# Batch attention: maxima reduced over 16 score blocks at once, and another order of the matmuls in a half unit

**Trace summary.** The page is one execution under the profiler, slowest core; times in us unless marked ns, Lnnn a source line. Parts: engine busy times, 40 slices in busy tenths (PEclk is TensorE's granted clock), DMA queues, the critical chain, the costliest instruction groups (busy, mean ns, idle before and its releaser), DMA issues. The chain is left out here.

```text
span 1734.9 us, 41972 instructions
## 1 busy us (share of the span) xinstructions
PE 1435.8 (83%) x14758; PEld 1112.4 (64%) x14759; DVE 1244.1 (72%) x2603; ACT 886.2 (51%) x1437; POOL 1031.9 (59%) x746
## 2 busy tenths in 40 slices
PE   7768999999999999994499947888988449999980
PEld 5545666666666666652399946666666349999970
DVE  5569999999999999994466637777777453333328
ACT  7728888888888888883144412222222124444430
POOL 7626888888888888888344414445554444444440
PEclk9959999999999999997699969888888679999995
DMA  7963333333333333211633221111110022222218
GB/s 230 295 176 83 80 82 82 82 81 81 80 81 81 83 88 86 68 26 35 189 96 96 71 77 61 62 61 62 61 60 25 26 57 68 65 67 66 62 55 290
DMA packets 113329, 155.19 MB, mean 89 GB/s; under 512 B 18080, under 2 KB 84896, under 8 KB 108576
## 3 DMA queue, kind: packets, MB, share of 16 engines
q1 hardware_dynamic: 88352, 115.03, 24.3%
q0 software_dynamic: 13600, 28.45, 5.0%
q10 hardware_dynamic: 11232, 9.73, 1.7%
HBM read 95.33 MB, written 57.82 MB: 88 GB/s over the span
## 5 line engine op out<-in xcount | busy, mean ns | idle before, releaser
L920 ACT ACTIVATE Ex<-pB 128x512 f32<-128x512 f32 x512 | 514.8, 1082 | 84.8 <-PE pB L730 80.3
L961 POOL TENSOR_TENSOR V<-Ex,R 128x4096 f32<-128x4096 f32 x64 | 474.3, 7411 | 98.1 <-DVE R L840 98.0
L818 DVE TENSOR_REDUCE mg<-pA 128x128 f32<-128x1024 f32 x256 | 297.6, 1204 | 4.2 <-PE pA L713 3.9
L834 DVE TENSOR_REDUCE Z<-Ex 128x64 f32<-128x2048 f32 x128 | 290.7, 2273 | 4.6 <-ACT Ex L920 4.5
L730 PEld LDWEIGHTS pB<-qk 72*128 72x128 bf16 x2048 | 157.8, 97 | 122.6 <-issue 1.5
L725 PE MATMUL pB<-mh,identb 128*128 128x512 bf16 x512 | 196.9, 385 | 36.2 <-ACT Ex L920 35.4
L1112 POOL DMA_INDIRECT y_d<-x1yb,x1xb x136 | 130.6, 960 | 151.2 <-issue 79.6
L730 PE MATMUL pB<-qk 72*128 72x128 bf16 x2048 | 198.9, 219 | 0.0
L725 PE MATMUL pB<-ml,identb 128*128 128x512 bf16 x512 | 194.1, 379 | 0.0
L740 PE MATMUL pO<-V,Vh 128*8 128x128 f32 x4096 | 161.4, 278 | 12.6 <-POOL V L961 12.5
L713 PE MATMUL pA<-qk 72*128 72x128 bf16 x2048 | 162.8, 224 | 8.7 <-DVE mg L818 4.9
(11 more groups left out here) (232 smaller groups left out, 2469.9 us busy)
## 6 DMA issues: line engine op xcount, KB each, us to landing
qk<-qs_d SPq DMA_DIRECT2D x96, 192.0 KB
qk<-ks_d SPq DMA_DIRECT2D x96, 192.0 KB
x1xb<-xs_d SPq DMA_DIRECT2D x136, 64.5 KB
f_ye<-y_d SPq DMA_DIRECT2D x16, 512.0 KB, 4.8
qs_d<-parts SPq DMA_DIRECT2D x16, 384.0 KB, 2.8
ks_d<-parts SPq DMA_DIRECT2D x16, 384.0 KB, 3.1
x0xb<-xs_d SPq DMA_DIRECT2D x72, 64.5 KB
xn_d<-xn SPq DMA_DIRECT2D x16, 258.0 KB, 3.2
```

The source lines that it names most:

```text
L818: dve.tensor_reduce(mg[:, :, g], pA[:, g % 2, :, :].rearrange("p b q -> p q b"), AX.X, ALU.max).then_inc(b_red, 1)
L834: dve.tensor_reduce(Z[:, q], Ex[:, j, q, :], AX.X, ALU.add).then_inc(b_sum, 1)
L920: act.activation(Ex[:, j, :, BG * g:BG * (g + 1)].rearrange("p q b -> p b q"), pB[:, g % 2, :, :], ACT.Exp).then_inc(b_exp, 1)
L961: pool.tensor_tensor(En[:, j % 2, :, :].rearrange("p b q -> p q b"), Ex[:, j, :, :], R[:, j % 2, :].unsqueeze(2).broadcast_to([P, P, B]), ...
```

**Timings so far.**

| what | value |
|---|---|
| time, median of 3 | 1738.22 us (1737.65 to 1742.57) |
| profiled execution: its own time / its span | 1736.86 / 1734.9 us |
| 240 to 400 us of the span: PE, DVE, ACT, POOL busy | 150.70, 158.97, 130.07, 134.59 of 160 us |
| granted TensorE clock there | 1.00 |
| 200 to 600 us: half units (nm reductions) | 38, so 10.53 us each |
| one operation, mean, whole span: maxima of 1024, sum Z of 2048, R, exponential | 1.204, 2.273, 0.953, 1.082 us |
| starts of the first reduction of pA in two half units in a row | 302.90 and 313.46 us |
| 200 to 600 us: exponentials of ScalarE's idle time ended by PE; PE's idle time ended by ScalarE | 49.3 us; 21.3 us in 38 waits |

**Computes.**

```python
B, S, DM, NH = 32, 256, 128, 16          # dk = 8
Q = (x @ Wq.T + bq).reshape(B, S, H, dk)
K = (x @ Wk.T + bk).reshape(B, S, H, dk)
V = (x @ Wv.T + bv).reshape(B, S, H, dk)
scores = jnp.einsum('bqhd,bkhd->hbqk', Q, K)
attn = jax.nn.softmax(scores, axis=1)    # over b
heads = jnp.einsum('hbqk,bkhd->bqhd', attn, V).reshape(B, S, dm)
...
```

**Patch.** The reduction of pA takes 16 blocks (2048 elements a partition) instead of 8, and pA holds one such group instead of two of 8; the groups of a half unit go from four to two, and mg from four columns to two. PE's order in one half unit goes from four times (8 products for maxima, 2 groups of scores, V's products for 2 groups) to two times (2 groups of scores, 16 products for maxima, 2 groups of scores, V's products for 4 groups).

```diff
-            GM = 2 * BG
+            GM = 4 * BG
...
-            pA = pb("pA", [P, 2, GM, P], ph)
+            pA = pb("pA", [P, GM, P], ph)
...
-                    if not isinstance(n, int) or n >= 2:
-                        pe.wait_ge(b_red, n - 1)
+                    if not isinstance(n, int) or n >= 1:
+                        pe.wait_ge(b_red, n)
...
-                        for g in range(0, NBG, 2):
-                            s1(g // 2)
+                        for g in range(0, NBG, NBG // NM):
                             if g == 0:
                                 pe.wait_ge(b_m, u + 1)
                             s2_group(NBG * u + g, s, j, g)
                             s2_group(NBG * u + g + 1, s, j, g + 1)
+                            s1(g // (NBG // NM))
+                            s2_group(NBG * u + g + 2, s, j, g + 2)
+                            s2_group(NBG * u + g + 3, s, j, g + 3)
                             if pv:
                                 pv_waits(u - 3, pv_h, pv_s, pv_j, g)
-                                pv_group(pv_s, pv_j, g)
-                                pv_group(pv_s, pv_j, g + 1)
+                                for m in range(g, g + NBG // NM):
+                                    pv_group(pv_s, pv_j, m)
...
                         if more:
                             group_max(u + 2, 1)
-                            group_max(u + 2, 2)
-                            group_max(u + 2, 3)
                             unit_max(u + 2, (j + 2) % 4)
```

More of the change, by code:

```diff
@@ L707, in s1_group @@
                 def s1_group(n, s, qh, kc, g):
-                    if not isinstance(n, int) or n >= 2:
-                        pe.wait_ge(b_red, n - 1)
+                    if not isinstance(n, int) or n >= 1:
+                        pe.wait_ge(b_red, n)
                     for c in range(GM):
                         tok = (GM * g + c) * P
-                        ins = nc.tensor.matmul(pA[:, g % 2, c, :],
+                        ins = nc.tensor.matmul(pA[:, c, :],
                                                qk[:, s, 1, kc * HT + tok:kc * HT + tok + P],
@@ L817, in group_max @@
                         dve.wait_ge(b_nm, u)
-                    dve.tensor_reduce(mg[:, :, g], pA[:, g % 2, :, :].rearrange("p b q -> p q b"),
+                    dve.tensor_reduce(mg[:, :, g], pA[:].rearrange("p b q -> p q b"),
                                       AX.X, ALU.max).then_inc(b_red, 1)
```

**Estimate beforehand.** VectorE was the bound; its saving of 26 to 32 us would become waiting, as a loop through PE takes 10.57 us a half unit against 10.56. With some 2 us more for filling the pipeline: 1740 us, between 1724 and 1753.

**Outcome.** About level: a run takes 0.3% more time than it did.

The changed kernel took 1742.34 us (median of 25, 1738.74 to 1747.05) against 1737.65 us (median of 25, 1734.15 to 1742.57): a ratio of 1.003, 95% interval 1.0022 to 1.0037. That is 4.7 us slower, where 1740 was predicted. The single profiled execution is above all 25 (1750.94 us, span 1749.0), and a part of that lies ahead of the batch attention and behind it; so stretches of the attention are compared here, not spans.

What follows compares the result with a forecast made beforehand.

Steps and rivals of the forecast that it cites:

- The loop becomes the limit: Steady half unit: loop through PE, 5.82 us plus 4.75 us, takes 10.57 us against 10.56, so VectorE's gain becomes a wait.
- VectorE's own work falls by 0.4 to 0.5 us: VectorE, each half unit: two wide reductions replace four and nm reads half as much; 26 to 32 us in all.
- The strongest way to the faster side: PE reaches the first filling earlier than added up; VectorE's own 10.1 us is the period, about 1712 us; faster: chance 0.30.
- Filling the pipeline costs some 2 us once: Start of the attention: filling the pipeline costs some 2 us more, paid once.
- The way to slower: Steady half unit: the two equal paths add their jitter, 0.15 us a half unit, 1750 us; slower: chance 0.29.

**Why the prediction was right, and where its sizes were off.**

**The main cause.** The wide reduction does take about 0.4 us a half unit off VectorE, the bound engine, but the new order of the matmuls puts the filling of the single maxima buffer behind a score group that waits for the last exponential, which waits for the rounding of the maxima, which waits for the maxima themselves. That loop takes back most of the gain in the steady part and costs time at the start. The run that shows it changed one line: with the rounding moved behind the last exponential, and nothing else, the changed kernel went from 1742.3 to 1718.7 us, its half unit from 10.49 to 10.16 us, its start from 59.8 to 54.0 us.

**The loop becomes the limit: right.** I added up 5.82 us from the second reduction through the loop to the first of the next half unit, and 4.75 us of PE's work from there to the next second one, 10.57 us in all, against 10.56 us of before. Measured were 5.84 us for the first part (310.61 to 316.45) and 4.62 to 4.65 us for the second, 10.490 us on average. V's products of four groups took 0.99 us by their starts (311.88 to 312.87), where I had doubled 0.56 us; that is the 0.13 us. In the first part VectorE's own work is as long as the loop (5.83 us when the loop was cut), as I had said; the loss is all in the second, where VectorE alone needs 4.33 us.

**VectorE's own work falls by 0.4 to 0.5 us: right, at the low end.** Where VectorE waited for nothing, the period was 10.16 us, 0.40 us below 10.56. The strongest way to the faster side named about 1712 us for VectorE at 10.1 us; when the loop was really cut, the kernel took 1718.7 us. Of the 0.40 us the change kept 0.07, 4.1 us in 58 half units.

**Filling the pipeline costs some 2 us once: far too small.** This is the term that was mis-sized, and I had put it down without a working; it was 11.0 us in the profiled execution. The medians leave less: 4.7 us slower in all and 4.1 us gained in the steady part make some 8.8 us, an estimate, for the start and all else. Two things make up the 11.0 us. With one buffer of 16 blocks, filling and reduction take turns for the first two half units, at the low clock: 4.9 us. With these two half units made in halves as before, the kernel took 1737.4 us, 4.9 less. Then, as long as there are no V's products to fill the gaps, the loop leaves PE idle for 0.55 and 1.41 us in a half unit, the granted clock falls back to 0.50 behind these waits, and the next filling takes 1.70 us by its starts instead of 0.90: 6.1 us with the waits themselves. How they divide between waits and clock was not measured. With the rounding moved behind the last exponential the clock never fell back and 5.8 us of the start were gone. The order of the matmuls alone, with narrow reductions and two buffers, had a steady period of 10.56 us as before and was 5.1 us slower, 4.7 us of it at the start. I had read PE's costs only from the steady part, where the clock is 1.00.

**The total.** 1740 was predicted and 1742.3 measured. The mechanism of the steady part was right, but that the total came this close is in part luck, since two errors partly cancel: the steady part gained 4 us where I had forecast no gain, and the start lost some 7 us more than my 2 by the medians, 9 by the profile. The way to slower that I named, jitter of two equal paths, did not come: the steady period was 10.49 us, shorter than either sum.

**What stays open.** The profiled pair differs by 7.4 us in this stage and the medians by 4.7 us. How often the clock falls at the start was seen in one execution of each kernel only (two times in the changed one, three with the first two half units in halves, once with the order alone, once with V's products in twos, never with the rounding moved), so that it varies from run to run is an argument and not shown. With V's products in twos, waits of 0.56 and 1.40 us and of 0.56 and 1.43 us left the clock high, and with the order alone 0.56 and 1.29 us did, while 0.58 and 0.93 us did not; so the lengths of the waits alone do not tell when it falls. The rounding stands in the same place in the kernel before, where PE also waits 0.56 us for the exponential behind it. Moving it there was not run; VectorE, busy 158.97 of 160 us there, leaves little to gain in the steady part, but the start might gain.

**What to carry to other kernels.**

Taking work off the busiest engine pays only as far as no loop of waits through the others is as long; add such a loop up from the distances of starts, and look for the one operation in an in-order queue that holds up a later one without need. Here it was a 0.3 us cast, one place too early in ScalarE's queue. When an order of matmuls is chosen, look at the stretches that feed nothing to the next engine, together with the loops that run through them: a stretch of 1.46 us stood beside a half unit of 10.30 us in one order, one of 1.55 us beside 11.00 us in another, in which the loop was still closed. And reckon the start of a stage by itself, with the clock and the gaps that it has there.

**What the runs showed of the hardware that I had not expected.**

With two score buffers of 512 elements, stretches of PE without scores of 0.90 and 0.99 us left VectorE's period as it was once the loop was cut (10.16 us). The same two pieces side by side, 1.90 us, went with a period of 11.15 us and a kernel 34 us slower than the changed one. Of two orders with shorter stretches, 1.46 us went with 10.30 us, and 1.55 us with 11.00 us and 29 us more than the changed kernel; in the second the loop was still closed, so the stretch is not shown to be the cause by itself. The clock fell back in the start behind two waits of 0.55 and 1.41 us, or 0.58 and 0.93 us, in one half unit, but not behind 0.56 and 1.29 us with the order alone, nor behind 0.56 and 1.43 us with V's products in twos. Where it falls is not told by the lengths of the waits alone. In the steady part, with V's products between, a wait of 0.99 us in each half unit left it at 1.00.
